# A four-layer kernel on one core: chunk 0's token tiles by transposes, the ids' load ahead of x's, beta on GpSimd, every second tile normalised by ScalarE

## The chip, the core and the metric

The kernel runs on one core of a Trainium2 chip. The core has TensorE (PE, matrix products into the accumulation memory PSUM), VectorE (DVE), ScalarE (ACT), GpSimd (POOL) and SyncE (SP), each with its own queue of instructions, in order, and 16 DMA engines. The engines meet by semaphores alone. The metric is the time of one execution on the device in microseconds; smaller is better. All data are fp32; the large products are each made as three products of operands split into an upper and a lower half.

## What is computed

Two sequences of 1024 tokens with 256 features go through four layers, each added to its input. What matters here is the first layer and the first product of the second; ids pick one of several sets of weights per sequence.

```python
    def _L0_cond_ref(hidden_states, language_ids, W1, b1, W2, b2, gamma, beta):
        ...
        h = jnp.einsum('bsh,bha->bsa', hidden_states, w1) + b1[language_ids][:, None, :]
        h = jax.nn.relu(h)
        adapted = jnp.einsum('bsa,bah->bsh', h, w2) + b2[language_ids][:, None, :]
        x = hidden_states + adapted
        mean = jnp.mean(x, axis=-1, keepdims=True)
        var = jnp.mean(jnp.square(x - mean), axis=-1, keepdims=True)
        normed = (x - mean) * jax.lax.rsqrt(var + LN_EPS)
        return normed * gamma[language_ids][:, None, :] + beta[language_ids][:, None, :]
    ...
    x = x + _L0_cond_ref(x, itok_B_0_8, L0_cond_W1, L0_cond_b1, L0_cond_W2, L0_cond_b2, L0_cond_gamma, L0_cond_beta)
    x = x + _L1_cond_ref(x, itok_B_0_2, L1_cond_Wi0, L1_cond_Wi1, L1_cond_Wo, L1_cond_sWi0, L1_cond_sWi1, L1_cond_sWo, L1_cond_g0, L1_cond_g1)
    x = x + _L2_cond_ref(x, itok_B_0_7, L2_cond_weight, L2_cond_bias)
    x = x + _L3_cond_ref(x, itok_B_0_7, L3_cond_W1, L3_cond_b1, L3_cond_W2, L3_cond_b2, L3_cond_We, L3_cond_be)
```

## The kernel before

The 2048 tokens are four chunks of 512. A chunk lies in SBUF with the features on the partitions (`xs[:, c, k]`, two halves k of 128 features). The adapter of layer 0 needs the tokens on the partitions for the mean and variance, so each chunk is also held as four token tiles of 128 tokens (z, or PSUM), and turned back at the end. The order of every engine is written out by hand; each instruction waits for semaphores that others count up.

Chunk 0 is the start of the kernel, and all that the change touches. In its steps:

- SyncE reads the language id from DRAM and loads `l0c`, the constants of layer 0 (weights, gamma, beta, biases). ScalarE's queue loads x of chunk 0 and then the ids; SyncE waits for the ids, reads one and loads the expert's weights in pieces of 384 KB into the four slots of `raw` (line 230).
- TensorE multiplies a zeroed tile `warm` (line 465). This opens the accumulation of the four token tiles in PSUM (`l0_first`), into which x is then added tile by tile by products with the identity (`first_tokens`, line 411): two tiles before l0c is awaited, two behind the weights' product (`l0_hidden`, line 398, x times W1).
- ScalarE makes the relu (line 644); TensorE adds the adapter's product to the four tiles (`first_adapted`, line 421).
- VectorE takes the statistics of each tile (bn_stats, line 815, and aggregate, line 792), for the tiles in two halves of two; ScalarE takes the square root of a half's variances (`first_deviation`, line 668); VectorE takes the reciprocal (line 820) and writes the normalised tiles z (line 823).
- TensorE turns z back (`l0_turn`, line 452), and weaves chunk 1's adapter products for two tiles (line 427) between these transposes; they need chunk 1's weights' product (line 398 again) and its relu.
- ScalarE has meanwhile added beta to x of chunk 0 (`l0_add_beta`, line 657); VectorE adds gamma times the turned z (`l0_finish`, line 807). This is x1.
- ScalarE copies x1 to its upper half x3h (line 692), VectorE takes the lower half (line 828). With them and the first expert piece TensorE starts layer 1 (`first_up`, lines 486 to 492).

Each expert piece in `raw` is split: ScalarE copies the upper half (`upper_half`, line 673), GpSimd subtracts it for the lower half (`lower_halves`, line 306), which frees the slot for the next load. `keep_busy` (line 405) issues products of `warm` that nobody reads.

## Time and profile before

| | us |
|---|---|
| median of three runs | 388.86 (388.81 to 389.17) |
| the profiled execution | 389.12 |
| its span | 387.0 |
| TensorE busy (matmuls) | 381.4 |
| VectorE busy | 197.8 |
| ScalarE busy | 171.2 |
| GpSimd busy | 107.7 |

Times in the rows are microseconds from the start of the span, unless marked ns. In the timeline a row is a run of equal instructions of one engine: its start, how long from the first one's start to the last one's end, and the number behind the x.
### The profile page before, as it was taken

The page shows a single profiled execution, that of the slowest core. Times are in us where ns is not written, and L with a number is a line of the kernel's source. Part 1 is how long each engine was busy: PE and PEld are TensorE (multiplying, and loading weights), DVE is VectorE, ACT ScalarE, POOL GpSimd, SP SyncE. Part 2 cuts the span into 40 slices and gives each one's busy share as a digit, 9 for nine tenths or more (in the row PEclk, how much of TensorE's full clock was granted, in tenths as well). Part 3 has the DMA queues.
Part 4 walks back from the last instruction along what each step waited for, and adds up shares of the span by engine and source line. Part 5 has one row for each costly group of instructions (what it writes and reads, how often), then busy time and mean ns, then how long its engine had stood idle before and what let it go on. Part 6 is the DMA issues. An engine that isn't in the chain of part 4 may idle for free.

```text
span 387.0 us, 4802 instructions
## 1 busy us (share of the span) xinstructions
PE 381.4 (99%) x1712; PEld 312.4 (81%) x1712; DVE 197.8 (51%) x310; ACT 171.2 (44%) x257; POOL 107.7 (28%) x78
## 2 busy tenths in 40 slices
PE   8999999999999999999999999999999999999996
PEld 6687787787888888888888888888888888888884
DVE  2864774365957566475433233585533332345522
ACT  3784745562254333554323432574333243454542
POOL 0575533744980999702000000500200000000000
PEclk9999999999999999999999999999999999999999
DMA  6965223100340222000100000000100000000101
GB/s 217 352 206 191 85 81 91 49 24 26 98 132 30 84 81 56 1 0 17 39 0 2 0 0 2 0 0 3 55 0 2 0 0 2 0 0 2 54 0 54
DMA packets 10455, 19.69 MB, mean 51 GB/s; under 512 B 3650, under 2 KB 4802, under 8 KB 10434
## 3 DMA queue, kind: packets, MB, share of 16 engines
q1 hardware_dynamic: 10288, 18.89, 15.0%
q10 hardware_dynamic: 146, 0.52, 0.4%
q8 instruction: 13, 0.21, 0.2%
q14 instruction: 8, 0.07, 0.1%
HBM read 17.31 MB, written 2.10 MB: 50 GB/s over the span
## 4 chain that ended last, share of the span: by engine, by line
PE 95%; DVE 1%; SPq 1%; DMA 1%; issue 1%; ACT 0%; DVEq 0%
PE ps L384 30%; PE ps L386 30%; PE ps L385 30%; PE ps L452 1%; PE ps L398 1%; DVE z L799 1%; SPq L239 1%; DMA l0c<-l_c 1%; PE ps L438 1%; PE ps L427 0%; PE ps L421 0%; PE ps L486 0%; PE ps L411 0%; PE ps L492 0%; PE ps L487 0%
## 5 line engine op out<-in xcount | busy, mean ns | idle before, releaser
L849 DVE TENSOR_TENSOR hid<-ps,hid 128x512 f32<-128x512 f32 x64 | 44.2, 690 | 92.4 <-PE ps L386 82.3
L713 ACT ACTIVATE hh<-hid 128x512 fp32r<-128x512 f32 x64 | 40.5, 632 | 97.9 <-DVE hid L849 97.9
L857 DVE TENSOR_TENSOR hl<-hid,hh 128x512 fp32r<-128x512 f32 x64 | 55.1, 861 | 35.9 <-ACT hh L713 35.4
L709 ACT ACTIVATE hid<-ps 128x512 f32<-128x512 f32 x64 | 38.1, 596 | 53.0 <-PE ps L386 51.6
L951 DVE TENSOR_TENSOR hl<-hid,hh 128x512 fp32r<-128x512 f32 x32 | 23.3, 727 | 38.8 <-ACT hh L743 38.8
L384 PE MATMUL ps<-x1h,eh 128*128 128x512 f32 x96 | 37.6, 392 | 0.0
L736 ACT ACTIVATE hid<-ps,l3b 128x512 f32<-128x512 f32 x32 | 22.1, 690 | 34.8 <-PE ps L386 33.4
L386 PE MATMUL ps<-x1l,eh 128*128 128x512 f32 x96 | 37.4, 390 | 0.0
L385 PE MATMUL ps<-x1h,el 128*128 128x512 f32 x96 | 37.4, 390 | 0.0
L385 PE MATMUL ps<-x1h,sl 128*128 128x512 f32 x96 | 37.4, 390 | 0.0
L386 PE MATMUL ps<-x1l,sh 128*128 128x512 f32 x96 | 37.4, 390 | 0.0
L384 PE MATMUL ps<-x1h,sh 128*128 128x512 f32 x96 | 37.4, 389 | 0.0
L384 PE MATMUL ps<-hh,l3h 128*128 128x512 f32 x64 | 25.1, 393 | 0.0
L288 POOL TENSOR_TENSOR x1h<-xs,zero 128x512 fp32r<-128x512 f32 x6 | 7.6, 1267 | 62.9 <-PE ps L386 62.9
L384 PE MATMUL ps<-hh,sh 128*128 128x512 f32 x64 | 25.0, 391 | 0.0
L384 PE MATMUL ps<-x3h,l3h 128*128 128x512 f32 x64 | 25.0, 391 | 0.0
L386 PE MATMUL ps<-hl,sh 128*128 128x512 f32 x64 | 24.9, 390 | 0.0
L386 PE MATMUL ps<-hl,l3h 128*128 128x512 f32 x64 | 24.9, 390 | 0.0
L385 PE MATMUL ps<-hh,sl 128*128 128x512 f32 x64 | 24.9, 390 | 0.0
L386 PE MATMUL ps<-hl,eh 128*128 128x512 f32 x64 | 24.9, 390 | 0.0
L386 PE MATMUL ps<-x3l,l3h 128*128 128x512 f32 x64 | 24.9, 390 | 0.0
L385 PE MATMUL ps<-hh,l3l 128*128 128x512 f32 x64 | 24.9, 390 | 0.0
(137 smaller groups left out, 762.5 us busy)
## 6 DMA issues: line engine op xcount, KB each, us to landing
raw<-l_e SPq DMA_DIRECT2D x16, 384.0 KB, 3.1
raw<-l_s SPq DMA_DIRECT2D x8, 384.0 KB, 3.0
out<-xs SPq DMA_DIRECT2D x8, 256.0 KB, 2.1
raw<-l_w SPq DMA_DIRECT2D x8, 224.0 KB, 2.4
xs<-x SPq DMA_DIRECT2D x3, 512.0 KB, 5.2
z<-x_tok SPq DMA_DIRECT2D x3, 512.0 KB, 7.1
xs<-x ACTq DMA_DIRECT2D x1, 512.0 KB, 3.3
g0s<-g SPq DMA_DIRECT2D x1, 512.0 KB, 6.3
```

What stands on the lines that cost most here:

```text
L239: load_l0(0, sp.value_load(ids[0:1, LANG:LANG + 1], min_val=0, max_val=l0_c.shape[0] - 1))
L288: pool.tensor_tensor(hi, src, zero[:].to_broadcast(src.shape) if src.ndim == 2 else zero[:].unsqueeze(1).to_broadcast(src.shape), ALU.add) ...
L384: pe.matmul(to, wh, xh, start=start, stop=False)
L385: pe.matmul(to, wl, xh, start=False, stop=False)
L386: return pe.matmul(to, wh, xl, start=False, stop=stop)
L398: mm = pe.matmul(l0_h_ps[c][h * A:(h + 1) * A], l0c[:, b, L0_W1 + k * A:L0_W1 + (k + 1) * A], xs[:, c, k, h * TPB * P:(h + 1) * TPB * P], ...
L709: act.activation(hid[:, s % 2], up[s % 2][:, 0], ACT.Gelu_apprx_tanh).then_inc(l1_gelu, 1)
L713: act.activation(hh[:, slot(i, s)], hid[:, s % 2], ACT.Copy).then_inc(l1_hi, 1)
L736: act.activation(hid[:, j % 2], up[j % 2][:, 0], ACT.Gelu, bias=l3b1[:, j:j + 1]).then_inc(l3_gelu, 1)
L849: dve.tensor_tensor(hid[:, s % 2], up[s % 2][:, 1], hid[:, s % 2], ALU.mult).then_inc(l1_mul, 1)
L857: dve.tensor_tensor(hl[:, slot(i, s)], hid[:, s % 2], hh[:, slot(i, s)].bitcast(F32), ALU.subtract).then_inc(l1_split, 1)
L951: dve.tensor_tensor(hl[:, slot(i, S1 + j)], hid[:, j % 2], hh[:, slot(i, S1 + j)].bitcast(F32), ALU.subtract).then_inc(l3_split, 1)
```

## The change

Five edits, all for chunk 0:

- The four token tiles are opened by the transposes themselves: `first_tokens` uses transpose mode and starts each tile's accumulation with its first transpose. All of them now stand behind the weights' product. The warm-up is 15 products of 128 columns by `keep_busy` in place of four of 256.
- On ScalarE's queue the ids are loaded ahead of x.
- GpSimd adds beta, ahead of the lower halves of the expert pieces; VectorE's `l0_finish(0)` waits for `first_beta`.
- ScalarE normalises the second tile of each half (tiles 1 and 3), as z = rs * tile + shift, with shift = -mean * rs made by VectorE for that tile, 128x1. TensorE waits for `first_norm` at these tiles.
- The copy of the first expert piece moves on ScalarE from behind chunk 1's relu to ahead of the first square root, and VectorE's order becomes: statistics of tiles 0 and 1, of tile 2, scale of half 0, statistics of tile 3, normalise tile 0, scale of half 1, normalise tile 2.

```diff
@@ gpsimd
+            pool.wait_ge(l0_h, 1)
+            pool.wait_ge(first_x, 1)
+            for k in range(KB):
+                pool.tensor_scalar(xs[:, 0, k], xs[:, 0, k], l0c[:, 0, L0_BETA + k:L0_BETA + k + 1], None,
+                                   ALU.add).then_inc(first_beta, 1)
             lower_halves(Q_E0, el, eh, n=SLOTS)
@@ tensor
                         mm = pe.matmul(l0_first[n][:, k * P:(k + 1) * P], xs[:, 0, k, n * P:(n + 1) * P], ident[:],
-                                       start=False, stop=False)
+                                       start=(k == 0), stop=False, is_transpose=True)
...
-                    pe.wait_ge(l0_norm, NT * c + n + 1)
+                    if c == 0 and n % TPB == 1:
+                        pe.wait_ge(first_norm, n // TPB + 1)
+                    else:
+                        pe.wait_ge(l0_norm, n // TPB + 1 if c == 0 else NT * (c - 1) + TPB + n + 1)
...
             pe.wait_ge(warm_ready, 1)
-            for n in range(NT):
-                pe.matmul(l0_first[n], warm[:], warm[:, 0:1].to_broadcast([P, D]), start=True, stop=False)
+            keep_busy(15)
+            l0_hidden(0)
             pe.wait_ge(ident_ready, 1)
-            pe.wait_ge(x_landed[0], 16)
-            first_tokens(range(TPB))
-            l0_hidden(0)
-            first_tokens(range(TPB, NT))
+            first_tokens(range(NT))
             first_adapted()
@@ scalar
+            def first_normalize(h):
+
+                n = h * TPB + 1
+                act.wait_ge(first_shift, h + 1)
+                act.activation(z[:, 0, n], l0_first[n], ACT.Identity, bias=shift[:, h:h + 1],
+                               scale=rs[:, 0, n:n + 1]).then_inc(first_norm, 1)
...
+            act.dma_start(ids_s[:], ids[:]).then_inc(ids_landed, 16)
             act.dma_start(xs[:, 0], x[0]).then_inc(x_landed[0], 16)
-            act.dma_start(ids_s[:], ids[:]).then_inc(ids_landed, 16)
...
-            l0_add_beta(0)
+            upper_half(0)
             first_deviation(0)
+            first_normalize(0)
             first_deviation(1)
             l0_relu_c(1, [0])
-            upper_half(0)
+            first_normalize(1)
             upper_half(1)
@@ vector
-                dve.wait_ge(l0_xb, c + 1)
+                dve.wait_ge(*((first_beta, KB) if c == 0 else (l0_xb, c)))
...
+            def first_scale(h):
+
+                at, n = slice(h * TPB, (h + 1) * TPB), h * TPB + 1
                 dve.wait_ge(l0_sd, h + 1)
                 dve.reciprocal(rs[:, 0, at], sd[:, 0, at]).then_inc(l0_rs, 1)
                 dve.wait_ge(l0_rs, h + 1)
...
+                dve.scalar_tensor_tensor(shift[:, h:h + 1], mv[:, 0, n, 0:1], -1.0, rs[:, 0, n:n + 1], ALU.mult,
+                                         ALU.mult).then_inc(first_shift, 1)
...
+            first_stats(0)
+            first_stats(1)
+            l0_moments(0, range(TPB))
+            first_stats(TPB)
+            first_scale(0)
+            first_stats(TPB + 1)
+            l0_moments(0, range(TPB, NT))
+            first_normalize(0)
+            first_scale(1)
+            first_normalize(1)
             l0_finish(0)
```

The order of the instructions moves in three places. On ScalarE, from chunk 0's relu to the upper half of x1, before (h is the relu's output, sd the deviation, eh the upper half of an expert piece; line numbers are each kernel's own):

```order
L644 ACTIVATE h<-ps,l0c 64x256 [waits l0_h]
L644 ACTIVATE h<-ps,l0c 64x256
L657 ACTIVATE xs<-xs,l0c 128x512 [waits first_x,l0_h]
L657 ACTIVATE xs<-xs,l0c 128x512
L668 ACTIVATE sd<-mv,eps 128x2 [waits l0_mv] x2
L644 ACTIVATE h<-ps,l0c 64x256 [waits l0_h]
L673 ACTIVATE eh<-raw 128x768 [waits raw_landed0]
L673 ACTIVATE eh<-raw 128x768 [waits raw_landed1]
L692 ACTIVATE x3h<-xs 128x512 [waits l0_x1] x2
```

The same stretch of ScalarE now:

```order
L651 ACTIVATE h<-ps,l0c 64x256 [waits l0_h]
L651 ACTIVATE h<-ps,l0c 64x256
L685 ACTIVATE eh<-raw 128x768 [waits raw_landed0]
L673 ACTIVATE sd<-mv,eps 128x2 [waits l0_mv]
L679 ACTIVATE z<-ps,shift,rs 128x256 [waits first_shift]
L673 ACTIVATE sd<-mv,eps 128x2 [waits l0_mv]
L651 ACTIVATE h<-ps,l0c 64x256 [waits l0_h]
L679 ACTIVATE z<-ps,shift,rs 128x256 [waits first_shift]
L685 ACTIVATE eh<-raw 128x768 [waits raw_landed1]
L705 ACTIVATE x3h<-xs 128x512 [waits l0_x1] x2
```

The two beta additions are gone, piece 0's copy stands ahead of the first deviation, and chunk 1's relu (the third h) stands behind the first normalisation and the second deviation.

On VectorE, from the statistics of chunk 0 to its normalised tiles, before (stats and mv are the statistics and their aggregates, rs the reciprocal deviation):

```order
L815 BN_STATS stats<-ps 128x6 [waits first_a] x2
L792 BN_AGGR mv<-stats 128x2 [waits l0_stats] x2
L815 BN_STATS stats<-ps 128x6 [waits first_a] x2
L792 BN_AGGR mv<-stats 128x2 [waits l0_stats] x2
L820 RECIPROCAL rs<-sd 128x2 [waits l0_sd]
L823 TENSOR_SCALAR z<-ps,mv,rs 128x256 [waits l0_rs]
L823 TENSOR_SCALAR z<-ps,mv,rs 128x256
L820 RECIPROCAL rs<-sd 128x2 [waits l0_sd]
L823 TENSOR_SCALAR z<-ps,mv,rs 128x256 [waits l0_rs]
L823 TENSOR_SCALAR z<-ps,mv,rs 128x256
```

The same stretch of VectorE now:

```order
L826 BN_STATS stats<-ps 128x6 [waits first_a] x2
L805 BN_AGGR mv<-stats 128x2 [waits l0_stats] x2
L826 BN_STATS stats<-ps 128x6 [waits first_a]
L832 RECIPROCAL rs<-sd 128x2 [waits l0_sd]
L834 SCALAR_TENSOR_TENSOR shift<-mv,rs 128x1 [waits l0_rs]
L826 BN_STATS stats<-ps 128x6 [waits first_a]
L805 BN_AGGR mv<-stats 128x2 [waits l0_stats] x2
L839 TENSOR_SCALAR z<-ps,mv,rs 128x256
L832 RECIPROCAL rs<-sd 128x2 [waits l0_sd]
L834 SCALAR_TENSOR_TENSOR shift<-mv,rs 128x1 [waits l0_rs]
L839 TENSOR_SCALAR z<-ps,mv,rs 128x256
```

The first reciprocal and the shift behind it now stand ahead of the statistics of the fourth tile and of the aggregates of half 1.

On TensorE, from the start to the turn of chunk 0, before (ps<-warm is the warm-up and `keep_busy`, ps<-ident,xs the token tiles, ps<-xs,l0c the weights' products, ps<-l0c,h the adapter's):

```order
L465 MATMUL ps<-warm 128x256 x4
L411 MATMUL ps<-ident,xs 128x128 x4
L398 MATMUL ps<-xs,l0c 64x256 x4
L411 MATMUL ps<-ident,xs 128x128 x4
L421 MATMUL ps<-l0c,h 128x256 x4
L398 MATMUL ps<-xs,l0c 64x256 x4
L405 MATMUL ps<-warm 128x128 x2
```

The same stretch of TensorE now:

```order
L412 MATMUL ps<-warm 128x128 x15
L405 MATMUL ps<-xs,l0c 64x256 x4
L418 MATMUL ps<-ident,xs 128x128 x8
L428 MATMUL ps<-l0c,h 128x256 x4
L405 MATMUL ps<-xs,l0c 64x256 x4
L412 MATMUL ps<-warm 128x128 x2
```

The token tiles' products ahead of the weights' product are gone, and eight transposes stand behind it in place of four matmuls.

## Rows read from the trace of the kernel before

**Rows 1.** The page, part 4: shares of the chain by engine

```profile
PE 95%; DVE 1%; SPq 1%; DMA 1%; issue 1%; ACT 0%; DVEq 0%
```

**Rows 2.** Waits of PE from 15 us: total us, times, longest us

```profile
PE ps L486 <- ACT x3h L692: 0.5, 1, 0.5
PE ps L452 <- DVE z L799: 0.2, 1, 0.2
```

**Rows 3.** The chain in order of time, 3 to 16 us: start us, us, what

```profile
3.54 2.46 DMA l0c<-l_c
...
6.14 1.08 PE ps L398 x8
7.22 1.09 PE ps L411 x8
...
13.01 0.45 PE ps L452 x4
13.46 0.75 DVE xs L807
...
14.23 0.64 ACT x3h L692
...
15.01 0.47 PE ps L486
```

**Rows 4.** Timeline, 5 to 15 us: start us, us, engine line op out<-in [idle before <-releaser]

```profile
5.36 0.87 SPq L230 DMA_DIRECT2D raw<-l_e  x2
...
9.78 0.73 DVE L815 BATCH_NORM_STATS2 stats<-ps 128x6 f32<-128x256 f32 x2
9.90 0.29 ACT L668 ACTIVATE sd<-mv,eps 128x2 f32<-128x2 f32 x1
...
10.43 0.30 DVE L792 BATCH_NORM_AGGREGATE mv<-stats 128x2 f32<-128x6 f32 x2
10.65 0.13 DVE L820 RECIPROCAL rs<-sd 128x2 f32<-128x2 f32 x1
...
10.82 0.99 DVE L823 TENSOR_SCALAR z<-ps,mv,rs 128x256 f32<-128x256 f32 x2
...
11.10 0.47 ACT L644 ACTIVATE h<-ps,l0c 64x256 f32<-64x256 f32 x1
...
11.47 1.57 ACT L673 ACTIVATE eh<-raw 128x768 fp32r<-128x768 f32 x2
...
11.75 0.60 PE L427 MATMUL ps<-l0c,h 65*128 65x256 f32 x2
...
12.39 1.82 POOL L306 TENSOR_TENSOR el<-raw,eh 128x768 fp32r<-128x768 f32 x1 [10.84 <-ACT eh L673]
```

**Rows 5.** Timeline of PE, 1 to 6 us

```profile
1.09 3.74 PE L465 MATMUL ps<-warm 128*128 128x256 f32 x8 [1.09 <-DVE warm L774]
...
4.67 1.06 PE L411 MATMUL ps<-ident,xs 128*128 128x128 f32 x8
```

**Rows 6.** DMA issues at 5.36 us: tile, queue, KB, us from issue to landing

```profile
raw<-l_e SPq DMA_DIRECT2D x1, 384.0 KB, 3.8
```

**Rows 7.** Timeline of DVE and POOL at two places, 14.9 and 98 us

```profile
14.90 1.67 DVE L828 TENSOR_TENSOR x3l<-xs,x3h 128x512 fp32r<-128x512 f32 x1
...
14.17 1.84 POOL L306 TENSOR_TENSOR el<-raw,eh 128x768 fp32r<-128x768 f32 x1
...
97.97 1.04 DVE L879 COPY gate_in<-gcols 128x4 f32<-128x4 f32 x1
...
97.84 1.15 POOL L291 TENSOR_TENSOR l3l<-raw,l3h 128x448 f32 x1 [0.17 <-POOL l3h L288]
```

**Rows 8.** Groups of POOL by shape: count | busy us, mean ns | idle before

```profile
L288 POOL TENSOR_TENSOR x1h<-xs,zero 128x512 fp32r<-128x512 f32 x6 | 7.6, 1267 | 62.9 <-PE ps L386 62.9
...
L346 POOL TENSOR_SCALAR_AFFINE_SELECT ident<-ident 128x128 f32<-128x128 f32 x1 | 0.3, 292 | 0.2 <-POOL ident L344 0.2
...
L1079 POOL MEMSET const-bfloat16-1.0<- 128x1 bf16 x1 | 0.1, 102 | 0.0
```

More of the change, by code:

```diff
@@ L148, in build @@
             scrap = sb0("scrap", [P, 1])
+            shift = sb0("shift", [P, KB])
             warm = sb0("warm", [P, P])
@@ L179, in build @@
         l0_norm, l0_t, l0_x1 = (sem("l0_" + n) for n in ("norm", "t", "x1"))
-        first_a, first_x = sem("first_a"), sem("first_x")
+        first_a, first_x, first_beta = sem("first_a"), sem("first_x"), sem("first_beta")
+        first_shift, first_norm = sem("first_shift"), sem("first_norm")
         hi_act = sem("hi_act")
@@ L392, in l0_hidden @@
                 if c == 2:
-                    pe.wait_ge(l0_norm, NT)
+                    pe.wait_ge(l0_norm, TPB)
                 if c == 3:
@@ L653, in l0_add_beta @@
                 act.wait_ge(l0_h, c + 1)
-                if c == 0:
-                    act.wait_ge(first_x, 1)
                 for k in range(KB):
@@ L809, in l0_finish, with first_stats @@
                                              ALU.mult, ALU.add).then_inc(l0_x1, 1)
-            for h in range(KB):
-                tiles = range(h * TPB, (h + 1) * TPB)
-                for n in tiles:
-                    dve.wait_ge(first_a, n + 1)
-                    dve.bn_stats(stats[:, 0, n], l0_first[n]).then_inc(l0_stats, 1)
-                l0_moments(0, tiles)
-            for h in range(KB):
-                at = slice(h * TPB, (h + 1) * TPB)
+            def first_stats(n):
+                dve.wait_ge(first_a, n + 1)
+                dve.bn_stats(stats[:, 0, n], l0_first[n]).then_inc(l0_stats, 1)
+            def first_scale(h):
+                at, n = slice(h * TPB, (h + 1) * TPB), h * TPB + 1
                 dve.wait_ge(l0_sd, h + 1)
@@ L821, in _, with first_normalize @@
                 dve.wait_ge(l0_rs, h + 1)
-                for n in range(h * TPB, (h + 1) * TPB):
-                    dve.tensor_scalar(z[:, 0, n], l0_first[n], mv[:, 0, n, 0:1], rs[:, 0, n:n + 1],
-                                      ALU.subtract, ALU.mult).then_inc(l0_norm, 1)
+                dve.scalar_tensor_tensor(shift[:, h:h + 1], mv[:, 0, n, 0:1], -1.0, rs[:, 0, n:n + 1], ALU.mult,
+                                         ALU.mult).then_inc(first_shift, 1)
+            def first_normalize(h):
+                n = h * TPB
+                dve.tensor_scalar(z[:, 0, n], l0_first[n], mv[:, 0, n, 0:1], rs[:, 0, n:n + 1],
+                                  ALU.subtract, ALU.mult).then_inc(l0_norm, 1)
+            first_stats(0)
[8 more added lines that the diff above has]
+            first_normalize(1)
             l0_finish(0)
```

## The prediction

> **What bounds the kernel now.** I read the head of the page and its chain first: TensorE carries 95% of the chain that ends the span of 387.0 us [rows 1]. The next question is where TensorE waits for somebody else. In its waits from 15 us on there are two, 0.7 us together in 372 us, and the larger, 0.5, is that of the very first expert product (line 486, 15.01), for the upper half that ScalarE makes of x1 (line 692) [rows 2]. From that product on nothing but TensorE's own matmuls sets the end. So an edit inside the first 15 us, and all of this change lies there, is worth exactly what it moves the start of line 486: one microsecond there is one microsecond at the end.
>
> Then the chain in order of time, for who holds that start [rows 3]. The constants l0c land at 6.00; from 6.14 to 13.46 the chain lies on TensorE alone, in ten pieces, of which the first two, the weights' product (1.08) and the second half of the token products (1.09), and the last, transposes of z, are shown. Only then come VectorE (line 807, 13.46), ScalarE (line 692) and line 486. The other engines run beside this, and the timeline shows with how little room [rows 4]: VectorE writes z from 10.82, each tile before TensorE asks for it; ScalarE's relu of chunk 1 ends at 11.10 + 0.47 = 11.57 and the product that needs it (line 427, woven between the transposes) starts at 11.75. A hand-over from ScalarE to TensorE takes some 0.1 (line 692 to 486: 14.87 to 15.01), so 0.05 to 0.1 us of slack is all there is. The reader is to see two things: making z sooner gains nothing, as TensorE gets to it no sooner; and making that relu later costs at once.
>
> **TensorE's order.** Behind the weights' product stood eight passes (four matmuls of two passes each, 1.09 [rows 3]); now eight transposes of one pass stand there. Four such transposes take 0.45 at the end of the chain [rows 3], 0.11 each, so eight take 0.9: between 0.2 less and no change, taken as 0. The four matmuls that went ahead of l0c lay in a wait and free nothing. The warm-up is 15 matmuls, 30 passes of 128 columns, in place of eight passes of 256. Those eight took 3.74, that is 0.47 each, 0.23 for 128 columns; the passes of 128 columns behind them, from 4.67, took 1.06 for eight, 0.13 each [rows 5]. From 1.09 to 4.67 that makes 15 or 16 passes, the other 14 or 15 take to 6.5 (6.2 if a pass is 0.11): the weights' product starts 0.1 to 0.4 late. In my forecast that is covered, because the late step below does not hang on it; without that cover it is paid.
>
> **ids ahead of x.** x's issue moves behind another DMA issue of ScalarE's queue and lands, say, 0.5 later: it was there when line 411 started at 4.67 [rows 5], so about 5.2 at the latest. Its first user now is the weights' product at 6.14, so 1 us of cover hides it. Behind ids hangs SyncE's first expert piece, issued at 5.36 [rows 4]. SyncE reads an id between chunk 1's x and this piece; with ids there sooner I give the piece a gain of 0 to 0.2, an estimate.
>
> **ScalarE.** Beta leaves it for GpSimd, and the copy of piece 0 (`upper_half(0)`, line 673, 1.57 for two, 0.8 each) moves in front of the first square root [rows 4]. The piece lands 3.8 after its issue, 9.16 [rows 6]; copy to 10.0, root (0.29) to 10.34 instead of 9.90 + 0.29 = 10.19. Alone that is 0.15 late, and a hidden 0.15.
>
> **VectorE.** Per half it now does one normalisation (two took 0.99 [rows 4]), and a new one-element operation, `shift`, that reads mv and rs, both in SBUF. The order is what matters: reciprocal and shift of half 0 stand before the statistics of tile 3. Behind shift on VectorE are queued that bn_stats, two aggregates, the first z tile and the second reciprocal; ScalarE's normalisation, its second root and, behind them, chunk 1's relu wait for them, and TensorE's line 427 waits for that relu.
>
> Shift is ready at 10.34 + 0.04 + 0.13 + 0.04 = 10.55. What is GpSimd doing then? Ordered behind the token transposes (about 8.4) it adds beta twice, to about 10.1 (rival 2), and then takes the lower half of piece 0 as soon as the copy is there: in the trace 0.1 after it (11.47 + 0.8 to 12.39) [rows 4], so at 10.1 for 1.82 us, to 11.95. The copy that frees this lower half is the instruction just before the root on ScalarE, so shift always arrives some 0.4 us after GpSimd has begun.
>
> And the trace shows what VectorE does then [rows 7]. Line 828 reads two SBUF operands: it began at 14.90 under a GpSimd operation that ran 14.17 to 16.01, and took 1.67 instead of some 0.7 (it ended 0.55 after GpSimd did). Line 879 copies four elements: begun at 97.97, under one that ran 97.84 to 98.99, it took 1.04. Small size does not help. A one-element operation with two SBUF operands is not among the rows; its price lies between 0 (it passes) and the rest of GpSimd's operation, 11.95 - 10.55 = 1.4. I take 1.4: line 828 has the operands, line 879 the size.
>
> The Trainium skill ("SBUF — State Buffer", section on the two separate sides) states a rule for it: VectorE and GpSimd share a pair of ports as an exclusive lock for a whole instruction, and a VectorE operation with two SBUF inputs is among those that block. Both rows agree, and by that rule shift blocks too.
>
> **The sum.** Shift ends at about 12.0. ScalarE's normalisation takes 0.47 (line 644, also 256 columns from PSUM with one column operand [rows 4]) to 0.6: to 12.55. VectorE's statistics and aggregates (0.42 and 0.15) end at about the same 12.55. Root to 12.87, relu to 13.36 instead of 11.57: 1.8 later, less the 0.05 to 0.1 of slack. Line 427 then starts at about 13.45 instead of 11.75; behind it TensorE has the same turn as before (1.7 to line 807, which starts at 13.46 now). So line 807 starts at 15.15. What follows it, 807, 692, 486, is unchanged; beta is long there, and ScalarE's copy of piece 1 (13.9 to 14.75) ends before line 692 wants it at 15.9. Line 486 moves from 15.01 to 16.7. With up to 0.2 off for the earlier piece I take +1.65. Against the profiled execution, 389.12, this gives 390.8; that execution is 0.26 above the median of the three runs, 388.86, so the forecast is **390.5**, and 390.2 to 391.1 for this case alone.
>
> **Rivals.**
> 1. Shift does not block (not slower). It ends at 10.7 under GpSimd's operation. Statistics of tile 3 still come behind it: aggregates end at 11.25, ScalarE's normalisation at 11.25, root 11.58, relu 12.05 instead of 11.57; line 427 starts 0.4 late, and so does the end: 389.3, within what can be told from no change. For it: no row shows one element with two operands. Against it: lines 828 and 879. It decides if shift lasts under 0.2 while GpSimd is busy.
> 2. Beta is slow on GpSimd, so the lower half has not begun at 10.55. Its nearest rows [rows 8] are a one-operand operation of 128 columns, 0.29, and a two-operand one of 512 columns, 1.27; these are the ends. Of the 0.29 some 0.10 is what a memset of one column takes, so 512 columns at the same rate make 0.10 + 4 x 0.19 = 0.86, which I take, as beta reads one tensor. With two of length d from 8.4, d above 1.08 puts shift in the wait for beta instead, and ahead of the lower half: 8.4 + 2.54 = 10.95 at the upper bound. That gives +0.4 to +0.9: 389.3 to 389.8.
> 3. TensorE's clock. If the fast rate came only after the warm-up, 30 passes of 0.23 reach to 8.0, 1.9 late; the two delays add in part, +3, 391.9. Also, were the transposes to leave TensorE at 1.2 GHz, the chain from 7.22 to 13.46 [rows 3] would take up to twice its 6.2 us: up to 395. The Trainium skill ("TensorE: Matmul & The Clock Gate", Part 4) says that the full clock does not come with transposes, and gives about 275 ns for one. In this trace four take 0.45 us together [rows 3], so I give it little.
> 4. Faster. It would need TensorE's part from 6.14 to 13.46 to shrink, or l0c to land sooner: l0c is issued at 3.54 behind SyncE's own id reads [rows 3], which may lose 0.2 when x's transfer starts later. The warm-up's end eats that. I find no second source, so 388.6 at best, which is still no change.
>
> **How the numbers follow.** The forecast has 0.62. Rivals 1 and 2 together 0.27, of which 0.04 come out above the bound; rival 3 0.06; rival 4 and an unseen gain 0.05, of which 0.03 beyond the bound. A measurement of this kernel tells 0.2%, 0.8 us, from no change. So slower 0.62 + 0.04 + 0.06 = 0.72, same 0.23 + 0.02 = 0.25, faster 0.03. The range takes in the forecast's own and rivals 1 and 2 from 389.2, and leaves out rival 3 and any gain: 389.2 to 391.2.
>
> **What would show it.** In the changed profile: shift of half 0 lasts over 1 us and ends with GpSimd's first lower half, while that of half 1 lasts under 0.2; chunk 1's relu starts near 12.9; a hole in TensorE's row before the turn; line 486's product at 16.7 and no new wait after it. A short shift makes rival 1 true, a shift that ends with a beta operation rival 2, a weights' product that starts after 7 rival 3. If the first expert product starts at 15 or earlier, the view that VectorE's order decides was wrong.

## The result and the profile after

| | before | after |
|---|---|---|
| median, us | 388.86 (388.81 to 389.28) | 391.12 (390.66 to 391.20) |
| profiled execution | 389.12 | 391.12 |
| its span | 387.0 | 389.2 |

The changed kernel takes 1.0052 times as long, 95% interval 1.0042 to 1.0063: 2.3 us slower by the medians, 2.2 by the spans. The time lies inside the predicted range and on the predicted side. The steps behind it hold only in part, and most of what follows is about that. In the sessions of the experiments the kernel before scattered more (388.6 to 390.9 us, medians 389.0 to 389.6). Its spans scattered less, 386.8 to 387.8 with medians of 387.1 to 387.3: in 27 of its 89 executions 2.3 to 3.1 us lie outside the span, where 1.8 is usual, and no trace shows what they are. So every run below is told twice: by its ratio to runs of before on the same chip, and by how far its median span lies above theirs, which leaves that part out.

First the chain's shares on the page of after, and TensorE's waits from 15 us on (what was waited for: us in total, times, longest), which answer to [rows 1, 2]:

```profile
PE 95%; DVE 3%; ACT 1%; issue 0%; DVEq 0%
```

```profile
PE ps L493 <- ACT x3h L705: 0.6, 1, 0.6
PE ps L462 <- DVE z L839: 0.5, 1, 0.5
PE ps L462 <- DVE z L812: 0.2, 1, 0.2
```

Line 493 is the first expert product, 486 before. Behind it there is still no wait but the 0.2 that was there before, so the start of that product sets the end: it moved from 15.01 to 17.15, by 2.14 of the 2.2 us. In thirteen of the fourteen records here, whatever the kernel, the span is 372.0 to 372.1 longer than that start (372.3 in the fourteenth, whose clock fell). The new wait of 0.5 is for a z tile of VectorE (line 839) during the turn.

The chain of after in order of time (start, us, what), which answers to [rows 3]:

```profile
1.07 6.20 PE ps L412 x30
7.28 1.01 PE ps L405 x8
8.29 1.02 PE ps L418 x8
9.31 0.45 PE ps L428 x2
...
11.43 0.32 DVE shift L834
...
12.31 0.43 DVE z L839
...
12.87 1.53 DVE shift L834
14.40 0.47 DVE z L839
...
14.91 0.67 PE ps L462 x4
...
15.59 0.76 DVE xs L820
...
16.37 0.64 ACT x3h L705
...
17.15 0.47 PE ps L493
```

Before, this chain began with a load (l0c, landed at 6.00), then lay on TensorE to 13.46. Now it begins with the warm-up: 30 passes from 1.07 to 7.27, and only then the weights' product (line 405), although l0c had landed at 5.56. From 9.79 to 14.87 it lies almost wholly on VectorE, with a one-element operation of 1.53 us in it: `shift` of half **1** (line 834). That of half 0, at 11.43, took 0.32.

The timeline of after shows what stood beside the two shifts and when l0c was issued:

```profile
2.59 0.39 SPq L226 DMA_DIRECT2D l0c<-l_c  x1
...
9.51 3.11 POOL L354 TENSOR_SCALAR xs<-xs,l0c 128x512 f32<-128x512 f32 x2 [7.99 <-PE ps L418]
9.79 0.84 ACT L685 ACTIVATE eh<-raw 128x768 fp32r<-128x768 f32 x1 [0.48 <-DMA raw<-l_e]
...
12.59 1.80 POOL L308 TENSOR_TENSOR el<-raw,eh 128x768 fp32r<-128x768 f32 x1
12.80 0.44 PE L462 MATMUL ps<-ident,z 128*128 128x128 f32 x2
```

Beta (line 354) took 3.11 us for two, 1.56 each. The lower half of piece 0 (line 308) therefore ran from 12.59 to 14.39, and the shift that began under it ended at 14.40, with it. To set against this, two rows of the timeline of before, the first and the last transposes of the turn:

```profile
11.54 0.38 PE L452 MATMUL ps<-ident,z 128*128 128x128 f32 x2
...
12.84 0.60 PE L452 MATMUL ps<-ident,z 128*128 128x128 f32 x4
```

The delay of after at five places of the path, all starts in us:

| | before | after | later by |
|---|---|---|---|
| weights' product | 6.14 | 7.21 | 1.07 |
| first transposes of the turn | 11.54 | 12.80 | 1.26 |
| last transposes of the turn | 12.84 | 14.91 | 2.07 |
| x1 (line 807, now 820) | 13.46 | 15.59 | 2.13 |
| first expert product | 15.01 | 17.15 | 2.14 |

So in this record half of the loss is there before the adapter has begun (the start), 0.2 arises up to the turn, 0.8 inside it (most of it the held shift), and 0.1 behind it.

### The profile page after: what moved, and what is told of

Read it like the earlier page. It is cut to its first block, busy times and chain, and to the rows that moved or that the text cites. A ratio compares the mean times of both kernels' runs of the same rounds, so it can differ in the third digit from the quotient of the medians.

```text
span 389.2 us, 4829 instructions
## 1 busy us (share of the span) xinstructions
PE 383.3 (98%) x1726; PEld 314.3 (81%) x1726; DVE 199.0 (51%) x310; ACT 171.0 (44%) x257; POOL 111.1 (29%) x80
## 4 chain that ended last, share of the span: by engine, by line
PE 95%; DVE 3%; ACT 1%; issue 0%; DVEq 0%
PE ps L391 30%; PE ps L393 30%; PE ps L392 30%; PE ps L412 2%; PE ps L462 1%; DVE z L812 1%; PE ps L445 1%; PE ps L405 1%; DVE shift L834 0%; DVE stats L826 0%; PE ps L493 0%; PE ps L418 0%; PE ps L499 0%; PE ps L494 0%; DVE z L839 0%
## 5 line engine op out<-in xcount | busy, mean ns | idle before, releaser
L884 DVE TENSOR_TENSOR hl<-hid,hh 128x512 fp32r<-128x512 f32 x64 | 56.2, 877 | 35.9 <-ACT hh L726 35.4
L978 DVE TENSOR_TENSOR hl<-hid,hh 128x512 fp32r<-128x512 f32 x32 | 23.3, 729 | 38.8 <-ACT hh L756 38.7
L391 PE MATMUL ps<-hh,eh 128*128 128x512 f32 x64 | 24.9, 389 | 0.0
```

Source lines behind the costliest of these rows:

```text
L391: pe.matmul(to, wh, xh, start=start, stop=False)
L884: dve.tensor_tensor(hl[:, slot(i, s)], hid[:, s % 2], hh[:, slot(i, s)].bitcast(F32), ALU.subtract).then_inc(l1_split, 1)
L978: dve.tensor_tensor(hl[:, slot(i, S1 + j)], hid[:, j % 2], hh[:, slot(i, S1 + j)].bitcast(F32), ALU.subtract).then_inc(l3_split, 1)
```

## The experiments

The theory after the first reading had two losses: a warm-up that outlasts the landing of l0c, and a shift held by GpSimd's lower half. Its rivals were that the held shift is only beside the path, that beta's length by itself is the loss, or that the start's other edits (ids, transposes) are. All edits are against the changed kernel unless it says "before".

### The kernel after once more

> The changed kernel once more, beside the next three and the same runs of the kernel before. Theory (two parts: TensorE's warm-up ends after l0c has landed, by an amount that depends on when the clock rises, and GpSimd's lower half holds up shift of half 1): the ratio is again 1.004 to 1.006, single times spread by about 0.7 us with the moment at which the clock rises (6.5 us in the first trace, 4.4 to 6.8 in those of its variants); shift of half 1 takes 1.4 to 1.6 and shift of half 0 about 0.3.

Measured: 391.28 us, ratio 1.0038 (1.0024 to 1.0053); its median span is 2.2 above that of before. In its record the weights' product starts at 7.05, the shifts take 0.32 and 1.53, the first expert product starts at 16.99. The loss and its parts are there again: 1.5 us by this ratio, and by the spans the 2.2 of the first comparison.

### Beta over 8 of 512 columns

```diff
-                pool.tensor_scalar(xs[:, 0, k], xs[:, 0, k], l0c[:, 0, L0_BETA + k:L0_BETA + k + 1], None,
+                pool.tensor_scalar(xs[:, 0, k, 0:8], xs[:, 0, k, 0:8], l0c[:, 0, L0_BETA + k:L0_BETA + k + 1], None,
```

> The changed kernel, with beta added by GpSimd to 8 of the 512 columns only (the rest of chunk 0 goes without beta), so that GpSimd takes the first lower half as soon as piece 0 is copied, near 10.7. Theory of the forecast (a two-operand GpSimd operation holds up the one-element shift until it ends): shift of half 0, ready at 11.4, takes 1.0 to 1.2 and ends with the lower half near 12.5; shift of half 1 finds GpSimd idle and takes under 0.35; the time stays within 0.4 of 391.1, since one stall takes the place of the other. Rival (the shift of half 1 was slow by itself or by its place): shift of half 0 keeps 0.32, shift of half 1 keeps 1.5.

A single execution: 390.83 us, beside a median of 389.48 of before, and a span 1.6 above its median. Beta is left out for the other 504 columns. Its timeline:

```profile
9.57 0.59 POOL L354 TENSOR_SCALAR xs<-xs,l0c 128x8 f32<-128x8 f32 x2 [8.04 <-PE ps L418]
10.38 1.81 POOL L308 TENSOR_TENSOR el<-raw,eh 128x768 fp32r<-128x768 f32 x1 [0.22 <-ACT eh L685]
...
11.49 0.72 DVE L834 SCALAR_TENSOR_TENSOR shift<-mv,rs 128x1 f32<-128x1 f32 x1
...
13.33 0.16 DVE L834 SCALAR_TENSOR_TENSOR shift<-mv,rs 128x1 f32<-128x1 f32 x1
...
14.70 0.60 PE L462 MATMUL ps<-ident,z 128*128 128x128 f32 x4
```

With beta short the lower half begins at 10.38, and it is now the shift of half 0 that lies under it: begun at 11.49, ended at 12.21, two hundredths after the lower half (10.38 + 1.81 = 12.19). That of half 1 falls in a gap of GpSimd and takes 0.16. This is the order of events that the prediction had, here with a beta of 0.31 instead of its 0.86. The first expert product starts at 16.87, only 0.28 sooner than in after, and the first transposes come 5.98 behind the weights' product, where they came 5.59 behind it in after: the hold has moved, not gone.

### GpSimd waits for both shifts before its first lower half

```diff
+            pool.wait_ge(first_shift, KB)
             lower_halves(Q_E0, el, eh, n=SLOTS)
```

> The changed kernel, with one more wait: GpSimd begins the lower halves only when both shifts are made. Theory (the lower half holds up shift of half 1): that shift takes under 0.35 instead of 1.53, tile 2 is normalised by 13.5, TensorE turns it at 14.3 behind chunk 1's adapter product instead of at 14.9, and the first expert product starts 0.6 earlier, near 16.5: 390.5. Rival (the shift's 1.53 has nothing to do with GpSimd): it stays, 391.1. Rival (the late lower half now holds up the first expert product instead): it ends near 14.9, too early for that; if it did, the time would be 391 or more.

Measured: 389.91 us, ratio 1.0016 (1.0004 to 1.0028); its median span is 0.7 above that of before. Lines are one higher here; the timeline:

```profile
12.26 0.16 DVE L835 SCALAR_TENSOR_TENSOR shift<-mv,rs 128x1 f32<-128x1 f32 x1
...
12.58 3.60 POOL L308 TENSOR_TENSOR el<-raw,eh 128x768 fp32r<-128x768 f32 x2 [0.57 <-DVE shift L835]
...
13.63 0.60 PE L463 MATMUL ps<-ident,z 128*128 128x128 f32 x4
```

With the lower half out of the way the same shift takes 0.16, and the last transposes start 1.45 behind the first (12.18) instead of 2.11: the 0.66 of the hold inside the turn is gone. The lower half starts as late as in after, and none of TensorE's waits is for it. What keeps this kernel above before can be read from three more rows:

```profile
6.60 1.08 PE L406 MATMUL ps<-xs,l0c 128*64 128x256 f32 x8 [0.32 <-DMA l0c<-l_c]
...
9.96 0.30 DVE L806 BATCH_NORM_AGGREGATE mv<-stats 128x2 f32<-128x6 f32 x2
...
10.29 0.29 ACT L674 ACTIVATE sd<-mv,eps 128x2 f32<-128x2 f32 x1
```

The weights' product started at 6.60, 0.46 later than in before and 0.61 sooner than in after, and here it waited for l0c, which landed at 6.46, and not for the warm-up. The root (line 674) follows the aggregates by 0.03, as in after. ScalarE's copy of piece 0, which the change put ahead of the root and which waits for a load, is recorded from 9.45 to 10.29, so it ends just as the root begins and costs nothing yet. The rest is the longer way to the first transposes (5.58 instead of 5.40) and 0.15 inside the turn.

### Shift by a form with one tensor operand

```diff
-                dve.scalar_tensor_tensor(shift[:, h:h + 1], mv[:, 0, n, 0:1], -1.0, rs[:, 0, n:n + 1], ALU.mult,
-                                         ALU.mult).then_inc(first_shift, 1)
+                dve.tensor_scalar(shift[:, h:h + 1], mv[:, 0, n, 0:1], rs[:, 0, n:n + 1], -1.0, ALU.mult,
+                                  ALU.mult).then_inc(first_shift, 1)
```

> The changed kernel with shift made as mean times (column operand rs) times -1, that is with one tensor operand in place of two. Theory A (it is the second SBUF tensor that makes VectorE wait for GpSimd): shift of half 1 takes 0.2 in spite of the lower half, tile 2 is turned 0.65 earlier: 0.6 below the changed kernel. Theory B (any VectorE operation of this kind that reads SBUF waits, as the subtraction with a column operand did in the kernel before, 128x2, 1.15): shift of half 1 keeps 1.4 to 1.6, and the time stays that of the changed kernel within 0.3.

Measured: 390.29 us, ratio 1.0013 (1.0001 to 1.0024); its median span is 1.3 above that of before. The same two numbers are multiplied, with rs as the column operand instead of a second tensor. The timeline:

```profile
12.75 3.63 POOL L308 TENSOR_TENSOR el<-raw,eh 128x768 fp32r<-128x768 f32 x2
...
12.93 0.21 DVE L834 TENSOR_SCALAR shift<-mv,rs 128x1 f32<-128x1 f32 x1
...
14.30 0.60 PE L462 MATMUL ps<-ident,z 128*128 128x128 f32 x4
```

It runs in 0.21 right under the lower half. So in this place it is the form with two tensor operands that is held: the size, the place and the data are the same. This edit of one operation takes away 1.0 us of the change's loss by the ratios (1.0038 to 1.0013 in the same session, intervals that just touch) and 0.9 by the spans; in the records the first expert product starts at 16.46 instead of 16.99, although the weights' product started 0.33 later.

One tensor operand is not always enough, though. The trace of before has a small operation with one tensor and a column operand that does wait for GpSimd:

```profile
110.57 1.15 POOL L291 TENSOR_TENSOR l3l<-raw,l3h 128x448 f32 x1 [0.17 <-POOL l3h L288]
110.60 1.15 DVE L906 TENSOR_SCALAR g_dif<-g_logits,gm 128x2 f32<-128x2 f32 x1
```

The same line takes 0.23 at 256.08, where GpSimd is idle. Why it is held with two elements per partition and the shift with one is not, no run here shows.

### A shorter warm-up: 10 products instead of 15

```diff
-            keep_busy(15)
+            keep_busy(10)
```

> The changed kernel with 10 instead of 15 products in the warm-up. Theory (the warm-up ran at the slow rate and made the weights' product 1.6 later than l0c's landing): 20 passes of 0.21 end at 5.4, the weights' product starts at 5.7 instead of 7.2, on the fast rate or, for a while, on the slow one. Of the 1.5 little comes through, since the first square root then waits for the copy of piece 0 (ends at 10.6, against 10.9 now): 390.2 to 390.9. Rival (the late start was the whole loss): 389.6. Rival (the start does not matter): 391.1.

Measured: 390.38 us, ratio 1.0030 (1.0010 to 1.0049); its median span is 0.95 above that of before. The weights' product starts at 6.29, 0.13 after l0c landed; the shift of half 1 is held for 1.54 as in after, and the first expert product starts at 16.45. The start is repaired in the record, the hold remains. Against the two ratios of after, 1.0038 and 1.0052, that is a gain of 0.3 to 0.9 us, with intervals that overlap; by the spans, 0.95 above before instead of 2.2, it is 1.25.

### The wait and the shorter warm-up together

> The changed kernel with both suspected causes taken away: GpSimd's first lower half waits for both shifts, and the warm-up has 10 products instead of 15. Theory: shift of half 1 takes 0.16, the weights' product starts as l0c lands, near 6.2; what is left against the kernel before is VectorE's longer way to the first z tile (0.3 to 0.4): 0.2 to 0.6 above the kernel before, ratio 1.0005 to 1.0015. Rival (more is lost than these two): ratio 1.002 or more. Rival (the rest of the change gains): ratio under 0.9995.

Measured: 390.44 us, ratio 1.0026 (1.0011 to 1.0040), above the wait alone at 1.0016, with intervals that overlap; its median span is 1.05 above that of before (0.7 with the wait alone). Its record is of one of the longer executions, with a span of 389.4 where the twelve have 387.5 to 390.3, and the timeline shows what happened in it:

```profile
6.42 1.98 PE L406 MATMUL ps<-xs,l0c 128*64 128x256 f32 x8 [0.71 <-DMA l0c<-l_c]
...
8.33 1.97 PE L419 MATMUL ps<-ident,xs 128*128 128x128 f32 x8
```

The weights' product and the transposes take 1.98 and 1.97 instead of 1.08 and 1.09: passes at half the rate up to 10.3. The granted clock is printed as 1.00 through this stretch as well, so the rate at the start is to be read from the passes. TensorE had stood idle for 0.71 behind the short warm-up. In the run with the shorter warm-up alone it had stood idle for 0.58, its weights' product took 1.30, and the transposes behind were fast (1.09). So, as far as one record each can tell, a warm-up that ends early carries a risk, and one that ends late a loss.

### The new start alone (before, with ids first, the weights' product first, transposes, 15 warm-up products)

```diff
-                                       start=False, stop=False)
+                                       start=(k == 0), stop=False, is_transpose=True)
...
-            for n in range(NT):
-                pe.matmul(l0_first[n], warm[:], warm[:, 0:1].to_broadcast([P, D]), start=True, stop=False)
+            keep_busy(15)
+            l0_hidden(0)
             pe.wait_ge(ident_ready, 1)
-            pe.wait_ge(x_landed[0], 16)
-            first_tokens(range(TPB))
-            l0_hidden(0)
-            first_tokens(range(TPB, NT))
+            first_tokens(range(NT))
...
+            act.dma_start(ids_s[:], ids[:]).then_inc(ids_landed, 16)
             act.dma_start(xs[:, 0], x[0]).then_inc(x_landed[0], 16)
-            act.dma_start(ids_s[:], ids[:]).then_inc(ids_landed, 16)
```

> The kernel before with the changed start alone: ids ahead of x, 15 warm-up products, the weights' product first, all token tiles by transposes; beta stays on ScalarE and VectorE normalises all four token tiles. By the theory of two separate losses (a start that waits for its own warm-up, and GpSimd's lower half that holds the shift) only the first is in it: the weights' product at 6.5 to 7.3 us, its line ahead of the first up-projection at 15.5 to 16.0, 389.7 to 390.2 us beside 389.2, a ratio of 1.001 to 1.0025. If the start costs nothing by itself, and all of the loss hangs on the two engines' new tasks, the time is that of the kernel before, 1.000 within 0.001.

Measured: 389.51 us, ratio 1.0011 (1.0002 to 1.0020); its median span is 0.5 above that of before. The timeline:

```profile
1.09 5.66 PE L405 MATMUL ps<-warm 128*128 128x128 f32 x30 [1.09 <-DVE warm L771]
...
6.68 1.08 PE L398 MATMUL ps<-xs,l0c 128*64 128x256 f32 x8
...
12.01 0.38 PE L452 MATMUL ps<-ident,z 128*128 128x128 f32 x2
```

The start costs by itself, 0.4 us by the ratio and 0.5 by the spans, and every step up to the first expert product (15.48, 0.47 late) follows it. The warm-up took 5.66 here and 6.20 in after with the same 30 passes. In six records it took 5.20, 5.66, 6.05, 6.20, 6.26 and 6.37: the passes stand 0.21 apart until TensorE's fast rate comes, 0.11 after, and it comes at another moment in each execution. Their weights' products start between 6.60 and 7.38, so 0.5 to 1.2 later than in the one record of before, and after's 1.07 is an ordinary value. In five of the six it is the warm-up that they wait for; in the one with 5.20 it is l0c. The ratio shows less than the middle of these, 0.4. Before's own start scatters too: with 372.0 behind the first expert product, its spans of 386.8 to 387.8 put the start of that product between 14.8 and 15.8 (an estimate). Its record shown here, with 387.0, is 0.1 to 0.3 earlier than its median executions. That accounts for a part of the difference, and the rest stays open.

### The new tasks alone (after, with the start and the loads' order of before)

```diff
-                                       start=(k == 0), stop=False, is_transpose=True)
+                                       start=False, stop=False)
...
-            keep_busy(15)
-            l0_hidden(0)
+            for n in range(NT):
+                pe.matmul(l0_first[n], warm[:], warm[:, 0:1].to_broadcast([P, D]), start=True, stop=False)
             pe.wait_ge(ident_ready, 1)
-            first_tokens(range(NT))
+            pe.wait_ge(x_landed[0], 16)
+            first_tokens(range(TPB))
+            l0_hidden(0)
+            first_tokens(range(TPB, NT))
...
-            act.dma_start(ids_s[:], ids[:]).then_inc(ids_landed, 16)
             act.dma_start(xs[:, 0], x[0]).then_inc(x_landed[0], 16)
+            act.dma_start(ids_s[:], ids[:]).then_inc(ids_landed, 16)
```

> The kernel before with the new tasks alone: GpSimd adds beta, ScalarE normalises every second token tile with VectorE's two-tensor shift; the start of the tensor engine and the order of the loads are those of before. By the two losses: the shift of half 1 is held up to 1.5 us by the lower half, tile 2's turn comes 0.7 us late and the first up-projection starts at 15.7 to 16.0 instead of 15.0, a ratio of 1.001 to 1.003. The sum of this loss and that of the start alone should be that of the whole change, 1.004 to 1.005. If the hold is hidden where the start is early, the ratio is 1.000.

Measured: 390.50 us, ratio 1.0033 (1.0020 to 1.0045); its median span is 1.35 above that of before. With the start alone at 1.0011 this makes 1.0044, and the whole change was 1.0052 and 1.0038: by the ratios the two parts add up to the change, by the spans they make 1.85 of its 2.2 us. Its timeline:

```profile
8.53 3.11 POOL L354 TENSOR_SCALAR xs<-xs,l0c 128x512 f32<-128x512 f32 x2 [7.00 <-PE ps L418]
...
10.42 0.84 ACT L688 ACTIVATE eh<-raw 128x768 fp32r<-128x768 f32 x1 [2.16 <-DMA raw<-l_e]
...
11.17 0.28 ACT L676 ACTIVATE sd<-mv,eps 128x2 f32<-128x2 f32 x1
...
11.60 1.80 POOL L308 TENSOR_TENSOR el<-raw,eh 128x768 fp32r<-128x768 f32 x1
11.69 1.73 DVE L837 SCALAR_TENSOR_TENSOR shift<-mv,rs 128x1 f32<-128x1 f32 x1
...
14.46 0.44 PE L462 MATMUL ps<-ident,z 128*128 128x128 f32 x2 [2.75 <-DVE z L842]
```

Here, unlike in after and in the expectation, it is the shift of half 0 that is held, for 1.73, to the lower half's end at 13.40, and with it all that the prediction had named behind it: TensorE waits 2.75 us at the turn. The piece landed at 10.40, its copy held the root to 11.17, and so the shift arrived 0.09 after GpSimd had begun. This execution, 392.99, is the slowest of eight (the others 389.88 to 391.21, with spans of 388.0 to 388.8 against 391.1), so which half is held in the others is not shown, and that the parts add up does not show that they are the same parts. Behind its 2.75 us of waiting the granted clock fell as well: busy times and clock by stretch (the number behind POOL's) from 16 to 19 us:

```profile
16.00:19.00 3.00, 3.00 (x14) 1.53 (x13) 2.16 (x4) 1.39 (x4) 1.82 (x1) 0.50 0.59 240
```

### One tensor operand, and 12 warm-up products

```diff
-            keep_busy(15)
+            keep_busy(12)
```

This edit stands on top of the shift with one tensor operand.

> The changed kernel with the shift taken by the form that reads one tensor and two scalars (no hold in the run of that alone), and 12 warm-up products of 128 columns instead of 15, which at 0.213 us a pass end at 1.07 + 24 x 0.213 = 6.18. By the theory that the start loses only what the warm-up overhangs the landing of the constants, the weights' product starts at 6.2 to 6.5, the first up-projection at 15.2 to 15.7, 389.2 to 389.7 us, a ratio of 0.9995 to 1.001. If a pause ahead of the weights' product lets the clock rise late, as it did with 10 products (10.22 in one record), the passes after it take 0.21 to 0.25 us and the ratio is 1.002 or more.

Measured: 389.77 us, ratio 1.0017 (1.0008 to 1.0026), and a median span 0.7 above that of before: the expectation was missed. The weights' product came in time and the shift was not held (0.21), but the first expert product (15.65) came at the late end of what was expected:

```profile
6.12 1.08 PE L405 MATMUL ps<-xs,l0c 128*64 128x256 f32 x8
...
9.52 0.84 ACT L685 ACTIVATE eh<-raw 128x768 fp32r<-128x768 f32 x1 [1.31 <-DMA raw<-l_e]
...
10.27 0.28 ACT L673 ACTIVATE sd<-mv,eps 128x2 f32<-128x2 f32 x1
...
12.04 0.44 PE L462 MATMUL ps<-ident,z 128*128 128x128 f32 x2 [0.42 <-DVE z L839]
```

The weights' product is as early as in before, and the first transposes still come at 12.04 instead of 11.54. ScalarE stands before the copy of piece 0 for 1.31 us, and the root follows the copy. That is a third loss, hidden in after, and it hangs on when the piece lands: 9.50 here, 8.70 to 9.77 in the eleven records with ids first. In the run with 10 products it landed at 8.86, its copy was done at 9.72, and the root waited only for the aggregates, done at 10.17.

The three stretches of the path, from the starts in each record:

| | weights' product to first transposes | to last transposes | to first expert product |
|---|---|---|---|
| before | 5.40 | 1.30 | 2.17 |
| new start alone | 5.33 | 1.30 | 2.17 |
| after | 5.59 | 2.11 | 2.24 |
| GpSimd waits | 5.58 | 1.45 | 2.18 |
| one tensor operand | 5.47 | 1.45 | 2.16 |
| one operand, 12 products | 5.92 | 1.44 | 2.17 |

Of the 0.81 by which after's second column exceeds before's, the hold is 0.66, and 0.15 stays with the new tasks in every run; the first column holds the new order on ScalarE and VectorE, which gains nothing in any run: without the new tasks it is 5.33.

### ids first alone (before)

```diff
+            act.dma_start(ids_s[:], ids[:]).then_inc(ids_landed, 16)
             act.dma_start(xs[:, 0], x[0]).then_inc(x_landed[0], 16)
-            act.dma_start(ids_s[:], ids[:]).then_inc(ids_landed, 16)
```

> The kernel before with a single edit, the ids' load ahead of x's on ScalarE's queue. Theory (x's transfer slows SyncE's second read of an id, 1.24 in the one trace and 0.48 in the other): l0c is issued near 2.6 and lands near 5.6 instead of 6.0, the weights' product starts near 5.75, the whole chain of TensorE follows: 388.4 to 388.5. Rival (a later step, chunk 2's x or piece 0, takes up the gain): 388.8. Rival (the shorter read belongs to another edit): l0c is issued at 3.5 as before and the time is 388.9.

Measured: 389.34 us, ratio 1.0000 (0.9986 to 1.0013); its median span is 0.15 above that of before. The chain of this kernel:

```profile
1.61 0.46 SPq L239
...
2.58 3.83 DMA l0c<-l_c
```

SyncE's second read takes 0.46 where it took 1.24 in before (from 1.78 in its chain), and l0c is issued at 2.58 instead of 3.54. It lands at 6.42, though, not before 6.00. In the ten other records with ids first (issued at 2.6 to 2.8) it lands between 5.56 and 6.46. The issue comes a microsecond sooner and the landing does not. What holds the load was not tried.

### The transposes alone, in the old places (before)

```diff
-                                       start=False, stop=False)
+                                       start=(k == 0), stop=False, is_transpose=True)
...
-            for n in range(NT):
-                pe.matmul(l0_first[n], warm[:], warm[:, 0:1].to_broadcast([P, D]), start=True, stop=False)
+            for _ in range(4):
+                pe.matmul(ps[:, 1, 0:D], warm[:], warm[:, 0:1].to_broadcast([P, D]), start=True, stop=True)
```

> The kernel before with one part of the change: the token tiles by transposes in the places where the products stood, two tiles ahead of l0c and two behind the weights' product; the warm-up's four products of 256 columns write to a bank that nobody reads. Theory (one pass per transpose where a product has two): behind the weights' product stand four passes instead of eight, 0.45 instead of 1.0; the adapter's products then wait for the relu of chunk 0 and start 0.3 earlier, and so does everything up to the first expert product: 0.3 below the kernel before, ratio 0.9985 to 1.0. Rival (a transpose costs as much as a product): no change in TensorE's rows.

Measured: 388.92 us, ratio 0.9982 (0.9971 to 0.9992). By the ratio this beats both kernels. By the spans it does not: its median, 387.1, is that of before in the same session. In its record the passes stayed at the slow rate longer than in before's, and the weights' product, started at 6.07, took 1.54 instead of 1.08.

### The transposes in the old places, and ids first

```diff
+            act.dma_start(ids_s[:], ids[:]).then_inc(ids_landed, 16)
             act.dma_start(xs[:, 0], x[0]).then_inc(x_landed[0], 16)
-            act.dma_start(ids_s[:], ids[:]).then_inc(ids_landed, 16)
```

> The kernel before with its token tiles by transposes in their old places (0.998 by itself) and ids loaded ahead of x. If the earlier issue of the constants' load brings their landing forward, 0.2 us or more are gained on 0.998: 0.9975 or less. If the landing is set by what else is on the queues, as in the run with ids first alone (issued at 2.58, landed at 6.42), it gains nothing, 0.998 to 0.9995.

Measured: 388.65 us, ratio 0.9986 (0.9975 to 0.9997); its median span is 0.4 below that of before. Here both measures show a gain, and as ids first alone had none, it is put down to the transposes. The timeline:

```profile
6.53 1.08 PE L398 MATMUL ps<-xs,l0c 128*64 128x256 f32 x8 [1.21 <-DMA l0c<-l_c]
7.54 0.66 PE L411 MATMUL ps<-ident,xs 128*128 128x128 f32 x4
```

Behind the weights' product four transposes take 0.66, where the eight passes of before took 1.16 in its timeline (from 7.16). From that product's start to the turn it is 5.19 instead of 5.40, a gain of 0.2. The ratio makes 0.5 of it, the spans 0.4. In both these kernels' records the first expert product starts at 15.19, not before the 15.01 of before's one record, which is an early one, so the rest of the gain shows in the medians alone; what it comes from stays open.

## Why the prediction was right or wrong

**What bounds the kernel: held.** The start of the first expert product moved by 2.14 and the span by 2.2.

**The hold: right mechanism, wrong half, and too dear.** The prediction let a one-element operation with two SBUF operands wait for the rest of a GpSimd operation, without a row for that case. The runs show it: 1.53, 0.72 and 1.73 us, each to the end of the lower half, and 0.16 to 0.21 with the lower half moved away or with one tensor operand. But it named half 0, with half 1 under 0.2, and in after half 1 was held and half 0 was not. The step that failed is beta's price: 0.86 was taken, 1.27 was the upper bound, 1.56 was measured. So beta, which also began 1.1 later behind the late start, ended at 12.62 and not at 10.1 (at 0.86 each it would have ended at 11.23, ahead of the first shift at 11.43); the first shift was long over, and the lower half met the second. The sum made the hold +1.65 through the root, the relu and line 427. In after it reached only the last transposes: 0.66 in the turn; the run with one tensor operand puts the whole of it at 0.9 (16.99 less 16.46, and 0.33 for the later start) to 1.0 us (the ratios). Rival 2 had seen that d above 1.08 takes the first shift out of reach, but let the matter end there: the second shift was not looked at again with a later lower half.

Under a beta operation the first shift took 0.32, twice its 0.16, but was not held. The Trainium skill ("SBUF — State Buffer", the section on the two separate sides) counts a VectorE operation with two SBUF inputs among those that block against a GpSimd operation that reads SBUF, for the whole instruction. The lower half agrees with that. Beta, which reads xs, began its second operation at 11.05 and ran to 12.62, and the shift under it ended at 11.75: there the trace disagrees.

**The warm-up: mis-sized, and the cover was not there.** An overhang of 0.1 to 0.4 was forecast and counted at nothing, "because the late step below does not hang on it". It was 1.07 in the record, since the fast passes did not come at 4.67 as in before, and it was paid: the held shift sat behind it in the same chain. The new start alone costs 0.4 by its ratio and 0.5 by its spans. Rival 3 came true in part: the weights' product did start after 7, as its sign was named, at 1.07 of the 1.9 that it had as its price.

**ids ahead of x: 0 to 0.2 forecast, no gain seen** (ratio 1.0000, known to some 0.5 us). x landed at 4.59 instead of 4.06, inside its cover. The piece was issued at 4.40 instead of 5.36, and landed at 9.77 instead of 9.12.

**ScalarE's copy ahead of the root: hidden in after, as said,** but only because of the late start. In the run with 12 products, where the weights' product starts in time, it holds the root by 0.5 us (aggregates done at 9.78, root at 10.27).

**The transposes: counted at no change.** The eight took 1.09 from the first one's start to the last one's end, the eight passes 1.16. In the old places, with four instead of eight passes behind the weights' product, they gain 0.4 to 0.5 us in the run with ids first, by the spans and by the ratio; in the run of the transposes alone the ratio shows a gain and the spans show none. The prediction had no case for this. The rival that they would leave TensorE at the low clock did not come: the eight were 0.11 apart in after.

So 390.5 came near 391.12 by two errors that offset each other: a hold too dear by some 0.7, and a start counted at nothing that costs 0.4 (by ratio) to 1.07 (in the record). That it came so near is in part luck.

## What to carry to other kernels

Before a small VectorE operation with two SBUF tensors is put beside GpSimd work, try it with one tensor and a column operand, and read its row: here that one line was worth 0.9 us of 389, while line 906, which has that form, was held all the same. Set the spans beside the times before a few tenths are believed: a gain of 0.7 us by one ratio here is not there in the median spans. A cost that is called hidden needs the name of what hides it and of the chain it would join; here the overhang of the warm-up stood in the same chain as the late step, so both were paid. When the price of one operation is out of the bounds, go through every meeting behind it again, since the collision may move to the next half.

## What was not expected of the hardware

- GpSimd's addition of a column to a tensor took 1.56 us for 512 columns and 0.31 for 8: 0.29 and 2.5 ns a column. Operations with two tensors took 1.27 for 512 columns [rows 8] and 1.80 for 768, so one tensor operand fewer bought nothing.
- This addition let VectorE's two-operand operation over one element pass in 0.32 (0.16 beside an idle GpSimd), the subtraction held the same operation to its own end. With one tensor operand the operation over one element passed in 0.21, and another over two elements was held for 1.15.
- The moment at which TensorE's passes become twice as fast differs from record to record behind the same beginning: the warm-up of 30 passes took 5.20 to 6.37 us.
- SyncE's second read of an id took 1.24 to 1.44 us where x's load of 512 KB had been issued 0.9 to 1.0 us ahead of it, and 0.46 to 0.63 where that was 0.3 to 0.5 us. The load behind it, issued 0.8 to 1.0 us sooner through this, landed at 5.56 to 6.46 instead of 5.92 to 6.00.
